# Windowed attention: 64 stationary columns instead of 128 in one of two probability-value matmuls

## The chip, the cores and the metric

The kernel runs on one core of a Trainium2 chip. The metric is the device time of one execution in microseconds. All times below are of the kernel before the change.

## The reference, cut to what matters

Two batches of 2048 tokens with 256 features go through a first attention with a window, then a second block with another attention and a mixture of experts. The change lies in the first attention:

```python
q = (x @ Wq).reshape(B, S, H, Dh)          # H = 16 heads, Dh = 64
k = (x @ Wk).reshape(B, S, H, Dh)
v = (x @ Wv).reshape(B, S, H, Dh)
scores = jnp.einsum('bihd,bjhd->bhij', q, k) * scale
allowed = (j <= i) & (j >= i - W)          # W = 64
scores = jnp.where(allowed[None, None, :, :], scores, jnp.finfo(scores.dtype).min)
attn = jax.nn.softmax(scores, axis=-1)
out = jnp.einsum('bhij,bjhd->bihd', attn, v).reshape(B, S, H * Dh)
return out @ Wo
```

## The kernel before

**Split numbers.** TensorE multiplies in a reduced 32-bit format (fp32r). To keep nearly full precision, each operand is held as a high part (rounded to fp32r, written by the scalar engine, ACT) and a low part (the rest, subtracted by the vector engine, DVE). A product is then the sum high x high + high x low + low x high; the product of two low parts is mostly left out.

**Values.** `v_st` holds the values as [128 keys, 5 blocks, 16 heads, 128 columns]. For each head, columns 0 to 63 are the high parts of its 64 features and columns 64 to 127 their low parts. So one matmul with 128 stationary columns of `v_st` gives in PSUM partitions 0 to 63 the product with the high parts and in partitions 64 to 127 that with the low parts.

**Probabilities times values.** The function `pv` (L792) does this for one head `hd` of one pair of heads `i`, and one chunk of 512 queries. The keys lie in five blocks (`BLOCKS`, L336), which meet 64, 192, 192, 192 and 128 query columns. For each block there are two matmuls into the same bank `b_o`: one moves the high parts of the transposed probabilities (`pT[..][0]`), the other the low parts (`pT[..][1]`). That makes ten matmuls in a call, and each has its own load of the stationary columns. Afterwards ACT copies partitions 64 to 127 of `b_o` to `half` (L471) and DVE adds partitions 0 to 63 and `half` (L577).

**Order of the work.** The tokens go in eight chunks of 512 (four for each batch), and a chunk in eight slots `w`, one per pair of heads. Each engine has its own list, written out by hand, of what it does in a slot. In slot `w` TensorE (PE) projects the keys and the queries of pair `w` (`pk`, `pq`, L736), makes the scores of pair `w - 1` (L778), transposes the probabilities of pair `w - 2` (L788, L789) in four parts, and does the two `pv` calls of pair `w - 3` and the output projection of pair `w - 4` (L811); `values` (L755) comes once or twice in some slots. `pv(i, 0)` stands ahead of `pq`, and `pv(i, 1)` near the end of the slot. So there are 2 x 8 x 8 = 128 calls of `pv`.

The scores use 64 rows of the array: the matmul of head 0 reads partitions 0 to 63, that of head 1 partitions 64 to 127, alternately. All other matmuls here use 128 rows and 128 columns.

Between chunks and slots there is other work on the same engines: DVE adds the output projection of the chunk before to the residual `wa_xr` (L620, L623) mostly in slot 4, and TensorE's `out_proj` of pair 0 waits for it; GpSimd (POOL) normalises the probabilities (L398) and modulates the next chunk's tokens `wa_xa` (L389, L391) in slots 5 and 6; in slot 7 TensorE transposes these tokens (`h_transposes`, L765), and the first projection of the next chunk waits for their low parts `wa_hTlo`. Waits are on semaphores and name no width.

Of the kernel before, what the change touches and what calls it, by code (L numbers as in the profile page):

```python
# [21 lines left out]
P = 128  # L22
# [15 lines left out]
DH = 64  # L38
WIN = 64
HP = H1 // 2  # L40
# [126 lines left out]
def windowed_attention(nc, sems, A, x1, mv2):  # L167

    with ExitStack() as ctx:
# [95 lines left out]
        v_st = sb("v_st", [P, CT + 1, H1, P], F32R)  # L265
# [15 lines left out]
        b_t, b_o = bank("b_t"), bank("b_o")  # L281
# [443 lines left out]
        def _(pe):  # L725
# [66 lines left out]
            def pv(need, i, hd):  # L792
                need("tlo", CT * (i + 1))
                need("oa", 2 * i + hd)
                if i % 4 == 0 and hd == 0:
                    need("vlo", CT * (i // 4 + 1))
                    need("vhalo", 16 * (i // 4 + 1))
                for j, (at, n, to) in enumerate(BLOCKS):
                    for w in range(2):
                        x = nc.tensor.matmul(b_o[:, to:to + n], v_st[:, j, 2 * (i % HP) + hd, :],  # L800
                                             pT[i % 2][w][:, hd, at:at + n], start=(j == 0 and w == 0),
                                             stop=(j == CT and w == 1), skip_group_check=True)
                x.then_inc(S["pv"], 1)
# [16 lines left out]
            def slot(need, nxt, g, w, live, more):  # L820
# [6 lines left out]
                if live(w - 3):  # L827
                    pv(need, w - 3, 0)
# [17 lines left out]
                if live(w - 3):  # L846
                    pv(need, w - 3, 1)
# [1236 lines left out]
```

## Time and profile before

| | |
|---|---|
| median of 3 runs | 2331.79 us (2331.2 to 2334.47) |
| profiled execution (its span from first to last instruction) | 2332.0 us |
| TensorE matmuls (PE) busy | 2047.4 us, 88% |
| TensorE weight loads (PEld) busy | 1778.9 us, 76% |
| VectorE (DVE) busy | 1668.4 us, 72% |
| ScalarE (ACT) busy | 1464.0 us, 63% |
| GpSimd (POOL) busy | 871.5 us, 37% |

The first attention runs to about 950 us, the second to about 1900, the experts from there to the end. Each matmul of the program appears twice: as a LDWEIGHTS under PEld (the load of the stationary columns, which overlaps PE) and as a MATMUL under PE. The records of neighbouring instructions overlap, so the pace of a stream is read from the distance between starts and not from a record's length. "128*128 128x192" is rows by columns of the stationary operand, then the moving operand.

### The profile page before, as it was taken

To read this page: it belongs to the slowest core of one execution; us is meant where nothing else is said; L and a number is where in the kernel's file an instruction comes from. 1 tells how busy PE (TensorE), PEld (TensorE's weight loads), DVE (VectorE), ACT (ScalarE), POOL (GpSimd) and SP (SyncE) were. 2 spreads that over 40 slices of the span, in tenths; PEclk is the share of its full clock that TensorE was granted. 3 is DMA by queue.
4 is the path that set the end of the run, shared out by engine and by line. 5 is a ranking of instruction groups with operands and counts; after the bars stand their busy time and mean duration, and the time that the engine had idled before them with its cause. 6 is when DMAs were issued, how large, how long until landed. Compare 5 with 4: busy or idle time off the path is not lost. (4 is left out here: it accounts for less than half of the span.)

```text
span 2332.0 us, 48690 instructions
## 1 busy us (share of the span) xinstructions
PE 2047.4 (88%) x13983; PEld 1778.9 (76%) x13983; DVE 1668.4 (72%) x4189; ACT 1464.0 (63%) x3617; POOL 871.5 (37%) x1569
## 2 busy tenths in 40 slices
PE   2899999999889899379999999899999968699997
PEld 1677777777777788368989888688888867588776
DVE  3567677767676776478888886688888857444668
ACT  2576676666667666248888885587888843245442
POOL 2243424333342433005544542155454523550505
PEclk7899999999999999699999999999999975899999
DMA  3100000000000000430000000000000012153625
GB/s 121 28 15 15 24 14 24 23 17 20 19 19 19 23 6 19 172 126 1 0 0 0 0 0 0 1 1 0 0 0 0 0 61 68 73 167 111 195 93 161
DMA packets 66377, 95.42 MB, mean 41 GB/s; under 512 B 7472, under 2 KB 56496, under 8 KB 66096
## 3 DMA queue, kind: packets, MB, share of 16 engines
q1 hardware_dynamic: 60080, 76.97, 10.3%
q0 software_dynamic: 6144, 16.79, 2.2%
q8 instruction: 50, 0.82, 0.1%
q14 instruction: 103, 0.84, 0.1%
HBM read 51.00 MB, written 38.54 MB: 38 GB/s over the span
## 5 line engine op out<-in xcount | busy, mean ns | idle before, releaser
L398 POOL TENSOR_SCALAR wa_prob<-wa_prob,wa_rinv 128x192 f32<-128x192 f32 x512 | 243.4, 491 | 545.9 <-DVE wa_rinv L567 545.8
L1098 ACT CAST la_pThi<-la_b_t 128x512 fp32r<-128x512 f32 x512 | 293.0, 588 | 139.7 <-PE la_b_t L1414 131.7
L1169 DVE TENSOR_TENSOR la_pTlo<-la_b_t,la_pThi 128x512 fp32r<-128x512 f32 x520 | 346.7, 684 | 44.4 <-ACT la_pThi L1098 41.9
L1037 POOL TENSOR_SCALAR la_prob<-la_prob,la_rinv,la_level 128x1024 f32<-128x1024 f32 x256 | 305.8, 1205 | 76.7 <-DVE la_rinv L1280 76.7
L1271 DVE TENSOR_REDUCE la_nmax<-la_b_s 128x1 f32<-128x1024 f32 x256 | 311.2, 1216 | 21.8 <-PE la_b_s L1403 21.7
L1414 PE MATMUL la_b_t<-la_ident,la_prob 128*128 128x128 f32 x2048 | 304.6, 277 | 11.6 <-DVE la_pTlo L1169 5.3
L1111 ACT ACTIVATE la_prob<-la_b_s,la_nmax 128x1024 f32<-128x1024 f32 x256 | 288.4, 1127 | 7.3 <-DVE la_nmax L1271 5.3
L1414 PEld LDWEIGHTS la_b_t<-la_ident,la_prob 128*128 128x128 f32 x2048 | 236.0, 141 | 63.0 <-DVE la_pTlo L1169 35.8
L1423 PE MATMUL la_b_o<-la_pThi,la_v_st 128*128 128x256 f32 x1024 | 271.1, 298 | 0.0
L1423 PE MATMUL la_b_o<-la_pTlo,la_v_st 128*128 128x256 f32 x1024 | 255.3, 282 | 0.0
L1403 PE MATMUL la_b_s<-la_khi,la_q_now 128*128 128x512 f32 x512 | 219.5, 429 | 13.9 <-ACT la_prob L1111 13.9
L458 ACT ACTIVATE wa_prob<-wa_prob,wa_nmax 128x192 f32<-128x192 f32 x512 | 229.3, 452 | 2.5 <-DVE wa_nmax L559 2.3
L1403 PE MATMUL la_b_s<-la_klo,la_q_now 128*128 128x512 f32 x512 | 203.1, 397 | 0.0
L1423 PEld LDWEIGHTS la_b_o<-la_pThi,la_v_st 128*128 128x128 f32 x1024 | 195.1, 191 | 2.7
L1423 PEld LDWEIGHTS la_b_o<-la_pTlo,la_v_st 128*128 128x128 f32 x1024 | 194.9, 190 | 2.6
L559 DVE CUSTOM_DVE_ANT_0 wa_prob<-wa_b_s,wa_mask 128x192 f32<-128x192 f32 x512 | 160.1, 349 | 38.9 <-PE wa_b_s L778 38.2
L788 PE MATMUL wa_b_t<-wa_ident,wa_prob 128*128 128x128 f32 x512 | 135.3, 290 | 13.1 <-issue 12.8
L1031 POOL TENSOR_TENSOR la_part<-la_rsum,la_level 128x2 f32<-128x2 f32 x128 | 25.2, 197 | 303.3 <-ACT la_level L1119 303.3
L536 DVE TENSOR_TENSOR wa_pT0lo<-wa_b_t,wa_pT0hi 128x384 fp32r<-128x384 f32 x128 | 70.9, 554 | 93.8 <-ACT wa_pT0hi L465 93.7
L536 DVE TENSOR_TENSOR wa_pT1lo<-wa_b_t,wa_pT1hi 128x384 fp32r<-128x384 f32 x128 | 71.1, 556 | 92.4 <-ACT wa_pT1hi L465 92.1
L789 PE MATMUL wa_b_t<-wa_ident,wa_prob 128*128 128x128 f32 x512 | 128.8, 278 | 0.0
L778 PEld LDWEIGHTS wa_b_s<-wa_kk,wa_qq 64*128 64x128 f32 x1536 | 99.5, 194 | 36.0 <-issue 33.0
(318 smaller groups left out, 5420.2 us busy)
## 6 DMA issues: line engine op xcount, KB each, us to landing
x_sorted<-la_zeros SPq DMA_DIRECT2D x10, 1024.0 KB, 10.8
ex_arena<-x_sorted SPq DMA_DIRECT2D x80, 128.0 KB, 2.3
y_sorted<-ex_arena SPq DMA_DIRECT2D x80, 128.0 KB, 1.7
ex_arena<-in_experts SPq DMA_DIRECT2D x9, 768.0 KB, 4.2
wa_xa<-in_x SPq DMA_DIRECT2D x8, 512.0 KB, 5.2
wa_v_st<-wa_v_st SPq DMA_DIRECT2D x16, 256.0 KB, 3.0
wa_xr<-in_x SPq DMA_DIRECT2D x8, 512.0 KB, 3.9
x_scratch<-wa_xr SPq DMA_DIRECT2D x8, 512.0 KB, 2.7
```

Source lines behind the costliest of these rows:

```text
L398: x = nc.gpsimd.tensor_scalar(p, p, rinv[:, r, hd:hd + 1], 1.0, ALU.mult, ALU.mult)
L458: x = nc.scalar.activation(p, p, ACT.Exp, bias=nmax[:, n % RING, hd:hd + 1], scale=-1.0, accum_out=rsum[:, n % RING, hd:hd + 1])
L536: nc.vector.tensor_tensor(out, source, hi.bitcast(F32), ALU.subtract).then_inc(S[sem], 1)
L559: x = nc.vector.tensor_tensor_reduce(prob[:, n % RING, hd, WIN:], b_s[hd][:, SW * (t % 2):SW * (t % 2) + KW], m, -float(DH) ** -0.5, 3.4e3 ...
L1037: nc.gpsimd.tensor_scalar(p, p, rinv[:, h:h + 1], level[:, h, j:j + 1], ALU.mult, ALU.mult).then_inc(S["pn"], 1)
L1098: nc.scalar.copy(pT[0][:, 4 * j:4 * j + 4, h % 2, :], b_t[j % 2][:].rearrange("p (k n) -> p k n", k=4)).then_inc(S["thi"], 1)
L1111: nc.scalar.activation(prob[:, h, HALF * j:HALF * j + HALF], b_s[:, 2 * j:2 * j + 2, :].rearrange("p a n -> p (a n)"), ACT.Exp, bias=nmax[ ...
L1169: return nc.vector.tensor_tensor(out, psum, hi.bitcast(F32), ALU.subtract)
L1271: nc.vector.tensor_reduce(nmax[:, h, j:j + 1], b_s[:, 2 * j:2 * j + 2, :].rearrange("p a n -> p (a n)"), AX.X, ALU.max, negate=True).then_ ...
L1403: x = nc.tensor.matmul(b_s[:, j, :], q_now[:, h, :], kk[w][:, 512 * j:512 * j + 512], start=(w == 0), stop=(w == 1))
L1414: x = nc.tensor.transpose(b_t[j % 2][:, P * (k % 4):P * (k % 4) + P], prob[:, h, P * k:P * k + P], ident[:])
L1423: x = nc.tensor.matmul(b_o[:, 0:2 * P], v_st[:, k, :], pT[w][:, k, :, :].rearrange("p h n -> p (h n)"), start=(k == 0 and w == 0), stop=(k ...
```

## The change

The second matmul of each block, which moves the low parts of the probabilities, takes only the first 64 stationary columns of `v_st` (the high parts of the values) and writes only partitions 0 to 63 of `b_o`. The product of low parts by low parts, which the kernel before had in partitions 64 to 127, is left out of the sum. The first matmul of each block, the number of instructions and all waits are as before.

```diff
                 for j, (at, n, to) in enumerate(BLOCKS):
-                    for w in range(2):
-                        x = nc.tensor.matmul(b_o[:, to:to + n], v_st[:, j, 2 * (i % HP) + hd, :],
+                    for w, wide in ((0, P), (1, DH)):
+                        x = nc.tensor.matmul(b_o[0:wide, to:to + n], v_st[:, j, 2 * (i % HP) + hd, 0:wide],
                                              pT[i % 2][w][:, hd, at:at + n], start=(j == 0 and w == 0),
                                              stop=(j == CT and w == 1), skip_group_check=True)
```

## Rows read from the trace of the kernel before

**Rows 1.** The page: busy us, share of the span, instructions, by engine.

```profile
PE 2047.4 (88%) x13983; PEld 1778.9 (76%) x13983; DVE 1668.4 (72%) x4189; ACT 1464.0 (63%) x3617; POOL 871.5 (37%) x1569
```

**Rows 2.** Busy by stretch: slot 0 of chunks 1 and 3, slots 4, 5, 7 of 3.

```profile
core 0: us, PE busy (x) PEld busy (x) DVE busy (x) ACT busy (x) POOL busy (x), PEclk, DMA share, GB/s
157.72:169.35 11.63, 11.63 (x90) 10.13 (x91) 7.00 (x26) 6.11 (x18) 4.09 (x10) 1.00 0.03 6
377.46:390.58 13.12, 13.12 (x90) 11.16 (x91) 7.02 (x27) 6.10 (x18) 4.08 (x10) 0.87 0.02 6
428.83:446.04 17.21, 13.32 (x94) 11.48 (x92) 12.98 (x42) 8.91 (x27) 4.60 (x10) 0.90 0.08 31
446.04:457.64 11.60, 11.60 (x93) 10.12 (x92) 9.10 (x32) 8.70 (x27) 4.29 (x10) 1.00 0.00 0
469.26:486.63 17.37, 11.75 (x95) 9.84 (x94) 11.20 (x38) 11.92 (x36) 7.10 (x14) 1.00 0.14 40
```

**Rows 3.** Waits of PE in chunk 3: us in total, times, longest.

```profile
PE wa_b_wo L811 <- DVE wa_xr L623: 3.1, 1, 3.1
PE wa_b_x L736 <- DVE wa_hTlo L536: 2.7, 1, 2.7
PE wa_b_x L765 <- DVE wa_qq L536: 1.8, 1, 1.8
PE wa_b_x L736 <- DVE wa_v_st L536: 1.3, 1, 1.3
PE wa_b_x L765 <- POOL wa_xa L391: 1.1, 1, 1.1
```

**Rows 4.** Line L800, one of its four tile pairs: duration ns min/median/max.

```profile
L800 PEld LDWEIGHTS wa_b_o<-wa_pT0hi,wa_v_st x320: 186/192/333, 94.7 to 936.2; 128*128 128x128 f32 x160
L800 PE MATMUL wa_b_o<-wa_pT0hi,wa_v_st x320: 192/273/507, 94.7 to 936.3; 128*128 128x192 f32 x96, 128*128 128x64 f32 x32, 128*128 128x128 f32 x32
```

**Rows 5.** Timeline of one call of pv: start us, us, engine, line.

```profile
405.01 0.19 PEld L800 LDWEIGHTS wa_b_o<-wa_pT1hi,wa_v_st 128*128 128x128 f32 x1
...
405.54 0.28 PE L800 MATMUL wa_b_o<-wa_pT1hi,wa_v_st 128*128 128x192 f32 x1
...
405.65 0.28 PE L800 MATMUL wa_b_o<-wa_pT1lo,wa_v_st 128*128 128x192 f32 x1
...
406.01 0.19 PEld L800 LDWEIGHTS wa_b_o<-wa_pT1lo,wa_v_st 128*128 128x128 f32 x1
```

**Rows 6.** Timeline of PE: transposes, then scores, then the output projection.

```profile
407.85 0.27 PE L788 MATMUL wa_b_t<-wa_ident,wa_prob 128*128 128x128 f32 x1
407.96 0.27 PE L789 MATMUL wa_b_t<-wa_ident,wa_prob 128*128 128x128 f32 x1
408.16 0.91 PE L778 MATMUL wa_b_s<-wa_kk,wa_qq 64*128 64x192 f32 x12
409.00 0.39 PE L811 MATMUL wa_b_wo<-wa_wohi,wa_oThi 128*128 128x256 f32 x1
409.23 0.28 PE L811 MATMUL wa_b_wo<-wa_wolo,wa_oThi 128*128 128x256 f32 x1
...
410.31 0.28 PE L811 MATMUL wa_b_wo<-wa_wolo,wa_oThi 128*128 128x256 f32 x1
```

**Rows 7.** Timeline of PE: matmuls that move 512 columns, in a projection.

```profile
402.75 0.63 PE L736 MATMUL wa_b_x<-wa_hTlo,wa_wqkvhi 128*128 128x512 f32 x2
...
403.22 0.63 PE L736 MATMUL wa_b_x<-wa_hThi,wa_wqkvlo 128*128 128x512 f32 x2
```

**Rows 8.** Busy by stretch, columns as in rows 2: inside slots 4 and 7.

```profile
429.62:439.74 10.12, 6.28 (x52) 4.84 (x50) 9.89 (x32) 6.47 (x19) 4.31 (x10) 0.99 0.00 1
471.74:477.34 5.60, 4.58 (x38) 3.76 (x36) 5.19 (x22) 4.58 (x14) 5.24 (x10) 1.00 0.01 3
```

**Rows 9.** Line L778, columns as in rows 4.

```profile
L778 PE MATMUL wa_b_s<-wa_kk,wa_qq x1536: 266/271/527, 73.4 to 923.4; 64*128 64x192 f32 x192
```

## The prediction

> **What bounds the kernel now.** I read the page's busy line first: over the whole span the tensor engine's matmuls are busy 88%, the vector engine 72%, the scalar engine 63% [rows 1]. An average over three stages does not say where a shorter weight load pays, so the second view is the busy time by stretch inside the first attention, the only stage that the change touches. There the work goes in slots, one pair of heads each, eight to a chunk of 512 tokens. Slot 5 of chunk 3 lasts 11.60 us and PE is busy for all of it, DVE for 9.10; slot 0 is PE busy throughout too [rows 2]. Slots 4 and 7 are different: 17.21 and 17.37 us with PE busy 13.32 and 11.75 [rows 2]. The third view, PE's waits over that same chunk, gives the pauses: 3.1 us for wa_xr, 2.7 for wa_hTlo, 1.8 for wa_qq, 1.3 for wa_v_st, 1.1 for wa_xa, 10.0 together [rows 3]. Everywhere else PE sets the time, so a shorter PE instruction there moves the end.
>
> What does PE do inside L800? The call writes ten pairs of load and matmul. There are 320 loads on each of four lines of the view, so 1280 loads in 128 calls, and as many matmuls [rows 4]. In one call the ten loads start from 405.01 to 406.01, nine steps in 1.00 us, 0.111 each, and the matmuls of 192 columns follow the same step (405.54, 405.65) [rows 5]. The step stays the same whether the matmuls between the loads move 64, 128 or 192 columns. A pace that does not depend on the moving width is the load's, not the matmul's.
>
> What would the matmul's own pace be? Matmuls of 256 columns start every 0.12 us (409.23 to 410.31, nine steps, 1.08 us), those of 512 every 0.235 (402.75 to 403.22, two steps) [rows 6, 7]. The line through both is 0.00045 us a column, which gives 0.091 us for 192 columns, 0.063 for 128 and 0.034 for 64. So for 192 columns only about 0.02 us of each load sticks out past its neighbour.
>
> **The change part by part.** It removes no instruction, adds none, moves none, and changes no wait or semaphore. It halves the stationary columns of the second matmul of each of five pairs, 5 x 128 = 640 loads. The scalar engine's copy of partitions 64 to 127 and the vector engine's sum read what they did before, at the same size, so they cost nothing more or less.
>
> *The narrow load.* No row has a load of fewer than 128 columns in this type. The bounds are 0.111 (it costs what the wide one does) and half of that, 0.056. Because the pace did not move with the matmul's width, I take it to be the shifting in of columns and choose 0.056. By the Trainium skill, "TensorE: Matmul & The Clock Gate", section LDWEIGHTS, a load takes its columns divided by 1.2 per ns, 107 ns for 128 and 53 ns for 64; the trace agrees for 128 (0.111 between starts [rows 5]) and the sum below would be nearly the same by it.
>
> *One pair, then one call.* A load can run under the matmul before it, so each leg lasts as long as the longer of the two. Before, a pair is 0.222. After, the leg with the narrow load is the matmul's own pace if that is longer than 0.056, and the leg with the wide load stays 0.111. For 192 columns: 0.091 + 0.111 = 0.202, a gain of 0.020, three times a call. For 128: 0.063 + 0.111, a gain of 0.048. For 64: 0.056 + 0.111, a gain of 0.055. Together 0.060 + 0.048 + 0.055 = 0.163 us a call, and 128 calls give 20.9 us. The unknown is the 192-column leg: at the 2.4 GHz of a full clock it cannot be under 0.080 (0.031 gained, 0.196 a call, 25.1 us in all), and with the 0.02 that the 512-column step has over 213 ns it is 0.100 (0.011 gained, 0.136 a call, 17.4 us).
>
> *What reaches the end.* Sixteen calls to a chunk, two to a slot. In slot 4 the vector engine runs almost without a break from 429.62 to 439.74 (busy 9.89 us of 10.12), where it finishes wa_xr, for which PE then waits [rows 8, 3]; the call inside that stretch, pv(1, 0), ends earlier for nothing. In slot 7 GpSimd's work from 471.74 to 477.34 (busy 5.24 us of 5.60) does the same to pv(4, 0) [rows 8], and PE's pause for wa_xa grows. In the other pauses PE waits for a chain that starts from its own last result (values to scalar to vector and back; pv(4, 1) to its sum and then wa_hTlo), so what is saved before them is passed on. That leaves 14 of 16: 20.9 x 14/16 = 18.3 us, with 15.2 and 22.0 at the ends above. If only slots that are PE busy throughout pass it on (0, 1, 3, 5, 6: ten of sixteen) it is 11 to 16; if every call does, up to 25. The stages after it do not change.
>
> The profiled span is 2332.0 us, 0.2 over the median of the runs, so 2332 - 18 = 2314.
>
> **The rivals.** *The narrow load drains the array.* The score matmuls at L778 use 64 rows of the array, their neighbours 128, and the trace shows what the switch costs: transposes start every 0.11 us (407.85, 407.96), but the first score follows 0.20 after (408.16); the twelve scores, six pairs, take 0.91 less the last record's 0.271, 0.64 us for five steps, which is 0.09 more than five of 0.11; then L811 starts 0.20 after the last pair and its next one 0.23 after that, where 0.12 is its step [rows 6, 9]. That is 0.18 to enter and 0.20 to leave, 0.19 a switch. If 64 columns count as another shape just as 64 rows do, each call has ten such switches, 1280 in all, 243 us, 213 with the covered calls taken out; less the gain that is some 190, 2525 us. This one decides the sign: at a switch price of 0.016 us (18.3 over 1120) the gain is gone. For it: the operands ask for exactly half the array's width, alternating each time. Against it: the scores are placed at partitions 0 and 64, two at once side by side (six pairs, twelve instructions), whereas the narrow matmul has nothing beside it and writes from partition 0. I give it 0.13. The Trainium skill, "TensorEngine Tiling (Array Packing)", Key Properties, says that changing the tiling mode, not just the tile, drains the engine; by it the time would be this rival's if 64 columns make a mode of 128 x 64, and the trace agrees with it for rows.
>
> *The load is not shorter.* If the pace of 0.111 is a fixed price per pair, nothing changes: 2332. For it: the record of a load is 0.19 long, so 0.08 of it is not columns. Against it: a fixed price would not be this near to that of the 256-column matmul. 0.08.
>
> *The clock takes part of it back.* Slot 0 lasts 11.63 us at a granted clock of 1.00 and 13.12 at 0.87 [rows 2]: after PE's pause at the end of slot 7 the clock falls from 2.4 to 1.2 GHz for a while, and after that for wa_xr in slot 4 (0.90) too. Each fall costs 1.5 us. With PE done earlier the pause of 1.3 us for wa_v_st could bring a third to each of seven chunks, 10.5 us, and 2324 would be left. For it: two of the pauses grow by 0.16 each. Against it: the matmuls themselves become denser, and a pause that does not grow has not brought a fall so far. 0.07.
>
> **How the numbers follow.** Forecast 0.72, drain 0.13, load not shorter 0.08, clock 0.07. About 0.2% (4.7 us) is what a measurement of this kernel can tell from no change. Faster: 0.72 + 0.07 less a little for a pass-through smaller than thought, 0.78. Same: 0.09. Slower: 0.13. The range leaves out the drain, and takes in the load that is not shorter: 2303 (25 passed on, and a few falls of the clock fewer) to 2333. The likeliest case alone is 2306 to 2321.
>
> **What the changed profile would show.** The matmuls of 64 stationary columns in a group of their own at L800, their loads some 0.05 us shorter in record (0.14 for 0.19); starts of a 192-column pair 0.20 apart for 0.22; slot 5 at 11.60 - 2 x 0.163 = 11.3 us, slots 4 and 7 shorter by one call's worth only; the waits for wa_xr and wa_xa longer by 0.16. If the loads before and behind a narrow one start late, with PE idle under "issue", it is the drain. If the narrow load's neighbours still keep 0.111, it is the second rival. A third fall of the granted clock in a chunk is the last.

## The result

The changed kernel takes 2311.93 us (median of 6 runs, 2307.28 to 2324.99), the kernel before 2333.3 (6 runs, 2331.2 to 2338.64). The ratio is 0.9914, with a 95% interval from 0.9894 to 0.9933: some 21 us faster, and the forecast was 2314. The profiled execution has a span of 2307.7 us, 24.3 under that of before.

The page's busy line, which answers to [rows 1]:

```profile
PE 2015.2 (87%) x13983; PEld 1747.0 (76%) x13983; DVE 1665.1 (72%) x4189; ACT 1456.9 (63%) x3617; POOL 868.8 (38%) x1569
```

The number of instructions is the same, and PE and PEld are 32 us less busy each (a part of that is the clock, see below). Line L800, two of its four tile pairs, now in two shapes (duration ns min/median/max, the other columns as in [rows 4]):

```profile
L800 PEld LDWEIGHTS wa_b_o<-wa_pT1hi,wa_v_st x320: 186/189/338, 105.5 to 918.7; 128*128 128x128 f32 x160
...
L800 PEld LDWEIGHTS wa_b_o<-wa_pT1lo,wa_v_st x320: 133/138/231, 105.6 to 918.8; 128*64 128x64 f32 x160
```

One call of `pv` on the timeline, which answers to [rows 5]; the four rows are the matmuls of 192 columns in the middle of the call:

```profile
395.86 0.26 PE L800 MATMUL wa_b_o<-wa_pT1lo,wa_v_st 128*64 128x192 f32 x1
395.95 0.28 PE L800 MATMUL wa_b_o<-wa_pT1hi,wa_v_st 128*128 128x192 f32 x1
396.06 0.25 PE L800 MATMUL wa_b_o<-wa_pT1lo,wa_v_st 128*64 128x192 f32 x1
396.15 0.27 PE L800 MATMUL wa_b_o<-wa_pT1hi,wa_v_st 128*128 128x192 f32 x1
```

From a wide matmul to the narrow one after it the start is 0.11 us (395.95 to 396.06), from the narrow to the wide one 0.09 (396.06 to 396.15); the pair takes 0.20 where it took 0.22. None of these matmuls waits for a drain of the array.

Busy time by stretch (columns as in [rows 2]): slots 0, 4, 5 and 7 of chunk 3, then slot 0 of chunk 1.

```profile
369.83:381.43 11.60, 11.34 (x90) 9.80 (x91) 6.73 (x27) 5.93 (x18) 4.07 (x10) 1.00 0.04 10
418.69:435.77 17.08, 13.11 (x93) 11.27 (x91) 12.98 (x42) 8.72 (x27) 4.58 (x10) 0.90 0.08 32
435.77:447.04 11.27, 11.27 (x94) 9.77 (x92) 9.02 (x32) 8.58 (x27) 4.26 (x10) 1.00 0.00 0
458.38:475.65 17.27, 11.47 (x96) 9.51 (x94) 11.21 (x38) 11.99 (x37) 7.06 (x14) 1.00 0.13 41
...
154.47:169.83 15.36, 15.36 (x90) 13.11 (x91) 7.06 (x26) 5.92 (x18) 4.07 (x10) 0.71 0.01 2
```

Slot 5 went from 11.60 to 11.27 us, 0.33 for two calls. Slots 4 and 7 lost 0.13 and 0.10 alone. The whole chunk, from the start of its slot 0 to that of the next, went from 109.17 us (377.46 to 486.63) to 105.82 (369.83 to 475.65), 3.35 us. Slots 1 to 7 together went from 96.05 us (390.58 to 486.63) to 94.22 (381.43 to 475.65): 1.83 us. Slot 0 lost 1.52. Its clock was at 0.87 of full before and is at 1.00 now, and that alone is worth 1.49 us, by chunk 1 of the kernel before, where slot 0 takes 11.63 us at 1.00 [rows 2]. The 0.33 us that its two calls save nearly vanish in a new pause: PE is busy for 11.34 us of 11.60 and waits 0.3 us for wa_nmax, which the vector engine writes (L559). In the kernel before it was busy throughout this slot. In chunk 1 the clock went the other way: slot 0 lasts 15.36 us at 0.71.

PE's waits in that chunk, which answer to [rows 3]:

```profile
PE wa_b_x L736 <- DVE wa_hTlo L536: 5.4, 2, 2.7
PE wa_b_wo L811 <- DVE wa_xr L623: 3.1, 1, 3.1
PE wa_b_x L765 <- DVE wa_qq L536: 1.8, 1, 1.8
PE wa_b_x L736 <- DVE wa_v_st L536: 1.3, 1, 1.3
PE wa_b_x L765 <- POOL wa_xa L391: 1.2, 1, 1.2
...
PE wa_b_s L778 <- DVE wa_nmax L559: 0.3, 1, 0.3
```

The two waits for wa_hTlo are the one ahead of this chunk's slot 0 and the one ahead of the next chunk's, 2.7 us each as before.

The granted clock over the profiled execution of the kernel before:

```profile
core 0: 2332.0 us, clock 0.938
```

and of the changed kernel:

```profile
core 0: 2307.7 us, clock 0.941
```

The six executions of the changed kernel go from 2307.28 us at 0.942 to 2324.99 at 0.933. A lower clock costs at most (1 - clock) x span, where PE never pauses; 0.009 x 2315 is 20.8 us, and the runs are 17.7 apart, in the order of their clocks. So most of the scatter goes with the clock, and for each kernel below I also give the median of time less (1 - clock) x span, called "at full clock".

It takes out too much, since a clock that is low while PE pauses costs nothing. In the profiled execution of the kernel before it takes out 144 us; the clock is at 1.2 GHz for 288 us there, and PE is busy for only 169 of them, so at most 84.5 us are lost. The excess is larger where the clock is lower: e9 below does some 1 to 4 us more work than the kernel before, by the slots, and comes out 9.6 us under it. So the figure is of use between kernels of nearly the same clock, and for e5, e8, e9 and e10 it is off by some us to more than 10. For the kernel before it is 2189.6, 2190.4, 2189.0 and 2188.6 in the four comparisons, for the changed one 2171.6: 17 to 19 less.

The slots give an estimate that does not need it. Chunk 3 gained 1.83 us in slots 1 to 7, and slot 0 gained 0.03 at full clock (11.63 to 11.60), or 0.33 where PE does not wait for wa_nmax. Eight chunks like it make 15 to 17 us, where the sum of the prediction gave 18.3. The other 7 to 9 of the 24.3 us by which the profiled execution is shorter are then the clock.

### The profile page after: what moved, and what is told of

It reads as the page before. It is cut to its first block and busy times, and to the rows that moved or that the text cites. A ratio compares the mean times of both kernels' runs of the same rounds, so it can differ in the third digit from the quotient of the medians.

```text
span 2307.7 us, 48690 instructions
## 1 busy us (share of the span) xinstructions
PE 2015.2 (87%) x13983; PEld 1747.0 (76%) x13983; DVE 1665.1 (72%) x4189; ACT 1456.9 (63%) x3617; POOL 868.8 (38%) x1569
## 3 DMA queue, kind: packets, MB, share of 16 engines
q1 hardware_dynamic: 60080, 76.97, 10.3%
## 5 line engine op out<-in xcount | busy, mean ns | idle before, releaser
L1414 PE MATMUL la_b_t<-la_ident,la_prob 128*128 128x128 f32 x2048 | 303.4, 277 | 11.5 <-DVE la_pTlo L1169 5.0
L1414 PEld LDWEIGHTS la_b_t<-la_ident,la_prob 128*128 128x128 f32 x2048 | 235.7, 141 | 62.8 <-DVE la_pTlo L1169 35.9
L559 DVE CUSTOM_DVE_ANT_0 wa_prob<-wa_b_s,wa_mask 128x192 f32<-128x192 f32 x512 | 159.9, 348 | 41.1 <-PE wa_b_s L778 21.2
L1730 POOL DMA_INDIRECT ex_xa<-y_sorted,ex_row x64 | 63.5, 992 | 167.5 <-PE ex_b_x L1926 68.5
```

The costliest lines, as they stand in the source:

```text
L559: x = nc.vector.tensor_tensor_reduce(prob[:, n % RING, hd, WIN:], b_s[hd][:, SW * (t % 2):SW * (t % 2) + KW], m, -float(DH) ** -0.5, 3.4e3 ...
L1414: x = nc.tensor.transpose(b_t[j % 2][:, P * (k % 4):P * (k % 4) + P], prob[:, h, P * k:P * k + P], ident[:])
```

## The experiments

All times are medians, with the ratio to the kernel before as run beside it (2333.0, 2334.3, 2334.2 and 2334.6 us in the four comparisons). Slot 5, which PE fills and where no fall of the clock lies, shows what two calls of `pv` cost.

| run | time | range | ratio (95%) | slot 5 | clock | at full clock, against before |
|---|---|---|---|---|---|---|
| before | 2333.0 | 2327.7 to 2341.1 | | 11.60 | 0.938 | |
| e1, edges | 2327.5 | 2325.1 to 2335.5 | 0.9978 (0.9963 to 0.9992) | 11.40 | 0.935 | -13.3 |
| e2, middle | 2322.7 | 2316.8 to 2325.6 | 0.9949 (0.9929 to 0.9968) | 11.46 | 0.939 | -8.5 |
| e3, grouped | 2310.8 | 2309.1 to 2315.2 | 0.9908 (0.9876 to 0.9940) | 11.25 | 0.939 | -19.8 |
| e4, 96 columns | 2321.2 | 2316.7 to 2326.1 | 0.9947 (0.9929 to 0.9965) | 11.35 | 0.937 | -14.9 |
| e5, all 64 | 2312.5 | 2307.8 to 2318.5 | 0.9911 (0.9889 to 0.9934) | 11.02 | 0.930 | -41.3 |
| e6, second attention too | 2312.9 | 2310.0 to 2313.5 | 0.9905 (0.9888 to 0.9923) | 11.26 | 0.940 | -18.6 |
| e7, late output projection | 2292.9 | 2288.2 to 2298.8 | 0.9812 (0.9789 to 0.9835) | 11.27 | 0.942 | -28.9 |
| e8, 32 columns | 2323.1 | 2320.2 to 2325.4 | 0.9947 (0.9926 to 0.9967) | 11.18 | 0.930 | -30.2 |
| e9, ten matmuls more | 2344.6 | 2339.3 to 2347.5 | 1.0038 (1.0024 to 1.0053) | 13.58 | 0.930 | -9.6 |
| e10, five matmuls more | 2327.7 | 2325.0 to 2330.0 | 0.9972 (0.9962 to 0.9982) | 12.42 | 0.936 | -10.5 |
| e11, order of slot 7 | 2276.0 | 2270.9 to 2279.0 | 0.9746 (0.9729 to 0.9764) | 11.31 | 0.941 | -47.1 |
| e12, e11 with 128 columns | 2299.5 | 2298.2 to 2303.8 | 0.9853 (0.9836 to 0.9869) | 11.63 | 0.940 | -27.8 |

**Which blocks gain.** e1 and e2 divide the change.

```diff
-                    for w, wide in ((0, P), (1, DH)):
+                    for w, wide in ((0, P), (1, DH if j in (0, CT) else P)):   # e1
+                    for w, wide in ((0, P), (1, P if j in (0, CT) else DH)):   # e2
```

> Narrow (64 columns) only for the blocks that move 64 and 128 columns; the three of 192 keep 128. By the leg theory (each leg lasts as long as the longer of load and matmul, 0.111 wide load, 0.056 narrow, 0.091 for 192 columns) a call gains 0.048 + 0.055 = 0.103 us, 11.5 us over 112 calls that count; slot 5 at 11.60 - 0.21 = 11.4 us. Rival, the gain seen in the changed kernel is mostly a fall of the clock that no longer comes in slot 0: then the time follows whether that fall is there, 1.5 us for each of seven chunks, about 2321 to 2323 without it and up to 11 us more or less by that alone, whatever the calls gain.

> Narrow only for the three blocks of 192 columns; those of 64 and 128 keep 128. Leg theory: 3 x 0.020 = 0.060 us a call, 6.7 us over 112 calls, slot 5 at 11.48 us. Rival (a narrow load saves its own 0.055 wherever it stands): 3 x 0.055 = 0.165 a call, 18.5 us, slot 5 at 11.27 us. Clock rival: 10 us more or less by the fall in slot 0.

Slot 5 in e1, then in e2 (busy by stretch):

```profile
442.21:453.61 11.40, 11.40 (x94) 9.91 (x91) 9.03 (x32) 8.65 (x27) 4.26 (x10) 1.00 0.00 0
```

```profile
440.43:451.89 11.46, 11.46 (x93) 9.97 (x92) 9.04 (x32) 8.68 (x27) 4.26 (x10) 1.00 0.00 0
```

Two narrow loads a call gain 0.20 in a slot, three beside 192 columns only 0.14: 0.10 and 0.07 a call, forecast 0.103 and 0.060. The rival that each narrow load saves its own 0.055 (11.27 for e2) is out. The totals do not follow: e1, with the larger saving, is only 5.5 us under the kernel before (11.5 forecast) at a clock of 0.935, and e2, with the smaller one, 10.3 (6.7 forecast) at 0.939.

**A price for changing the width.** e3 puts the five wide matmuls first and then the five narrow ones.

```diff
-                for j, (at, n, to) in enumerate(BLOCKS):
-                    for w, wide in ((0, P), (1, DH)):
+                for w, wide in ((0, P), (1, DH)):
+                    for j, (at, n, to) in enumerate(BLOCKS):
```

> The changed kernel with the ten matmuls of a call in another order: the five wide ones, then the five narrow ones, so 2 changes of width in a call instead of 10. Leg theory: the same sum, so the same time as the changed kernel within 3 us and slot 5 within 0.1 us of 11.27. Rival (a change of width has a price of its own, small enough to leave a gain): at 0.02 us a change 8 x 0.02 x 112 = 18 us faster than the changed kernel, slot 5 at 10.95 us.

2310.8 us against 2311.9, slot 5 at 11.25 against 11.27. Two changes of width a call cost the same as ten: the rival is out. The Trainium skill, "TensorEngine Tiling (Array Packing)", Key Properties, has a drain for a change of tiling mode. For rows the trace agrees [rows 6, 9]; 64 stationary columns written from partition 0 on are not such a change here.

**Does the load go by columns?** e4 takes 96, e8 takes 32 columns for the low parts.

```diff
-                    for w, wide in ((0, P), (1, DH)):
+                    for w, wide in ((0, P), (1, 96)):   # e4
+                    for w, wide in ((0, P), (1, 32)):   # e8
```

> 96 stationary columns for the low parts of the probabilities instead of 64 (a part of the product of low parts by low parts is in the sum again). Load by columns: 0.083 us. Leg theory: the 192-column legs stay at 0.091 (0.060 a call), the 128- and 64-column legs are 0.083 (0.028 each), 0.116 a call, 13.0 us; slot 5 at 11.37 us. Rival (96 columns count as the whole array, 0.111): no gain at all, 2332. Clock rival as in the others, 10 us either way.

> 32 stationary columns for the low parts of the probabilities instead of 64 (half of the features get no low part). Load by columns: 0.028 us. Leg theory: all three widths are then the matmul's own, 0.060 + 0.048 + 0.077 = 0.185 us a call, 20.7 us over 112 calls, 2.4 us more than the changed kernel; slot 5 at 11.23 us. Rival (a load has a floor near 0.056): the changed kernel's time.

The loads of e4, then of e8 (duration ns min/median/max):

```profile
L800 PEld LDWEIGHTS wa_b_o<-wa_pT1lo,wa_v_st x320: 160/165/280, 105.6 to 935.6; 128*96 128x96 f32 x160
```

```profile
L800 PEld LDWEIGHTS wa_b_o<-wa_pT1lo,wa_v_st x320: 107/111/173, 105.7 to 937.7; 128*32 128x32 f32 x160
```

The shortest records are 186 ns for 128 columns, 160 for 96, 133 for 64 and 107 for 32: 26 or 27 ns for each 32 columns, on top of 80 that stay. By the Trainium skill, "TensorE: Matmul & The Clock Gate", section LDWEIGHTS, a load takes 1/1.2 ns a column; an estimate from that is 26.7 ns for 32 columns, and the trace agrees with the step. Slot 5 is 11.35 and 11.18, forecast 11.37 and 11.23. The load theory stands; yet e8 takes 2323 us, 11 more than the changed kernel, with less work. The next runs are about that.

**Twice the change.** In e5 the high parts' matmuls are narrow too. It leaves out the product of the high parts of the probabilities by the low parts of the values and adds the rest twice, so it serves for the time alone.

```diff
-                    for w, wide in ((0, P), (1, DH)):
+                    for w, wide in ((0, DH), (1, DH)):
...
-                nc.scalar.copy(half[:, hd, :], b_o[DH:P, :]).then_inc(S["oc"], 1)
+                nc.scalar.copy(half[:, hd, :], b_o[0:DH, :]).then_inc(S["oc"], 1)
```

> 64 stationary columns for both matmuls of each block, and the copy to half reads partitions 0 to 63 of the bank (the product of high parts of the probabilities by low parts of the values is left out, the rest is summed twice). Leg theory: every load is 0.056, so every leg is the matmul's own: 6 x 0.020 + 2 x 0.048 + 2 x 0.055 = 0.326 us a call, twice the change's, 36.5 us over 112 calls; slot 5 at 10.95 us, about 2295. Rival (other engines take over as the bound once PE is this much shorter): slots 1, 5, 6 stay above 11.1 us with PE below 98% busy in them.

Slots 0, 4, 5 and 7 of chunk 3 in e5:

```profile
365.13:377.43 12.30, 12.30 (x90) 10.27 (x91) 6.99 (x26) 5.70 (x18) 4.06 (x10) 0.88 0.03 8
414.01:431.45 17.44, 13.35 (x91) 11.37 (x91) 12.98 (x42) 8.45 (x27) 4.59 (x10) 0.80 0.08 31
431.45:442.47 11.02, 11.02 (x94) 9.47 (x92) 8.94 (x32) 8.43 (x28) 4.26 (x10) 1.00 0.00 0
453.81:471.01 17.20, 11.15 (x95) 9.18 (x94) 11.32 (x38) 11.94 (x38) 7.05 (x14) 0.98 0.15 41
```

Slot 5 is 11.02, forecast 10.95, PE busy all the time. Slot 6 (442.47 to 453.81, 11.34) did not move from the changed kernel's 11.34 (447.04 to 458.38). Slots 1 to 3 and 5 to 7 together take 76.14 us (377.43 to 414.01, 431.45 to 471.01), the changed kernel's 77.14: 1.00 less, where the twelve calls had another 1.96 due. So the rival, that other engines take over, has a part: about half of the further gain does not arrive, and which engine takes it is not shown. The clock took the rest: 0.930 over the execution, 0.80 in slot 4 and 0.88 in slot 0. The time is that of the changed kernel: 2312.5.

**The clock and the length of a chunk.** e9 and e10 give the changed kernel more work in slot 5, ten and five matmuls whose result is overwritten.

```diff
                 bank_free(need, "qlo", i)
+                for _ in range(10 if i == 5 else 0):   # e10: range(5 ...)
+                    nc.tensor.matmul(x_bank("qlo", i)[:], wqkv[0][:, 0, P * i:P * i + P], hT[0][:, 0, :], start=True, stop=True)
                 project(x_bank("qlo", i)[:], P * i).then_inc(S["pq"], 1)
```

> The changed kernel with ten matmuls of 512 columns more in slot 5, into the bank that the query projection then overwrites: 10 x 0.234 = 2.34 us of PE work a chunk, about what the narrow loads took out (14 x 0.163 = 2.28). Theory of the chunk's length (a chunk of the old length meets the clock in the old way): the fall of the clock in slot 0 comes back, slot 0 at 13.1 us, chunks of 109.2, the whole near 2332. Rival (the narrow loads themselves or the shorter slots keep the clock up): slot 0 stays at 11.6 to 11.7, chunks of 108.1, the whole near 2328 minus nothing more, that is 2311.9 + 7 x 2.34 + 2.3 = 2331 with the clock no lower; the two differ in slot 0 and in the half-speed time of the stage (61 us in the kernel before, 44 in the changed one), not much in the total.

> As the run with ten, with five: 1.17 us of PE work more a chunk. Calls alone: 8 x 1.17 = 9.4 us over the changed kernel, 2321. Theory of the chunk's length: a length between that of the kernel before and that of the changed one (106.9) is no steady one, so slot 0 differs from chunk to chunk, with falls in some. Rival (density): slot 0 at 11.6 to 11.7 in all, every chunk 106.9.

Slots 0, 4, 5 and 7 of chunk 3 in e9:

```profile
380.17:395.69 15.52, 15.52 (x91) 13.20 (x91) 7.07 (x26) 5.93 (x18) 4.06 (x10) 0.70 0.01 3
432.96:450.03 17.07, 13.09 (x92) 11.22 (x91) 12.99 (x42) 8.71 (x27) 4.58 (x10) 0.90 0.08 32
450.03:463.61 13.58, 13.58 (x103) 11.64 (x102) 9.04 (x32) 8.56 (x27) 4.26 (x10) 1.00 0.00 0
474.96:492.95 17.99, 12.20 (x96) 10.07 (x94) 11.21 (x38) 11.99 (x37) 7.06 (x14) 0.88 0.16 41
```

The work of e9 cost what it should, 2.31 us in slot 5, and eight times that is 18.5. The run is 32.7 us slower than the changed kernel. The low clock is back in slot 0 with the narrow loads in place, so the rival (the narrow loads keep the clock up) is out. But it is not back as in the kernel before: 15.52 us at 0.70 for 13.12 at 0.87, and low at the end of slot 7 as well, so the chunk is 112.78 us (380.17 to 492.95) and not 109.2. The theory of the chunk's length is right in that the same loads give another clock when the chunk is longer, and wrong in its number.

Slot 0 of chunks 2, 3 and 4 in e10:

```profile
261.54:275.90 14.36, 14.36 (x90) 12.34 (x91) 7.14 (x26) 5.92 (x18) 4.06 (x10) 0.76 0.06 12
371.27:384.04 12.77, 12.77 (x90) 10.84 (x91) 7.00 (x27) 5.93 (x18) 4.06 (x10) 0.87 0.03 7
479.94:494.30 14.36, 14.36 (x90) 12.34 (x91) 7.10 (x26) 5.93 (x18) 4.06 (x10) 0.76 0.06 12
```

Here slot 0 does differ from chunk to chunk, 14.36 us at 0.76 and 12.77 at 0.87 in turns, as was expected of a chunk length between the two; the rival had 11.6 to 11.7 in all. By the sum 2321 was due and 2327.7 came. Same pauses, same calls, another chunk length, another clock: after a pause of PE the granted clock goes from 2.4 to 1.2 GHz or it does not, and for a longer or a shorter while, and which of these it is changes with the length of the work around the pause.

**Filling the pauses.** e7 and e11 leave the changed kernel's work as it is and change TensorE's order. In e7 the output projection of slot 4, which waits for wa_xr, comes after the third transposes and the value projection.

```diff
-                if live(w - 4):
+                if live(w - 4) and w != 4:
                     out_proj(need, w - 4)
                 if live(w - 2):
                     transposes(need, w - 2, 2)
...
                 if live(w):
                     for n in VALUES[w][:1]:
                         values(need, n)
+                if live(w - 4) and w == 4:
+                    out_proj(need, w - 4)
```

> The changed kernel, with TensorE's output projection of pair 0 in slot 4 put behind the third transposes and the value projection of that slot, so that this work fills the pause for wa_xr (3.1 us) that also brings a fall of the clock. Theory of the pauses: 1.5 to 2 us of the pause are filled and the fall of the clock in slot 4 (1.5 us) may go: slot 4 at 13.5 to 15.5 us instead of 17.1, 14 to 25 us in all over seven chunks. Rival (the order only moves the pause: the vector engine's list sets slot 4's end): no change beyond 3 us.

e11 in addition:

```diff
-                if more and w == SLOTS - 1:
-                    h_transposes(need, nxt, 0)
                 if live(w - 4) and w != 4:
                     out_proj(need, w - 4)
                 if live(w - 2):
                     transposes(need, w - 2, 2)
                 if more and w == SLOTS - 1:
+                    h_transposes(need, nxt, 0)
+                    pv(need, w - 3, 1)
                     h_transposes(need, nxt, 1)
...
-                if live(w - 3):
+                if live(w - 3) and not (more and w == SLOTS - 1):
                     pv(need, w - 3, 1)
```

> The kernel with the late output projection in slot 4, and in slot 7 TensorE's output projection and third transposes ahead of the first transposes of the next chunk's tokens, and the second probability-value call between the two halves of those. Theory of the pauses: the pauses for wa_xa (1.4 us) and for wa_qq (2.0) are filled in part, slot 7 at 14.5 to 16.5 us instead of 17.25, 6 to 20 us faster than the run with the late output projection alone (2293). Rival (the vector engine's and GpSimd's lists set slot 7's end): no change beyond 3 us.

Slots 0, 4, 5 and 7 of chunk 3 in e11:

```profile
354.07:366.88 12.81, 12.81 (x90) 10.96 (x91) 6.88 (x27) 5.93 (x18) 4.08 (x10) 0.87 0.10 24
404.07:418.07 14.00, 11.96 (x94) 9.63 (x92) 12.90 (x42) 9.21 (x28) 4.60 (x10) 1.00 0.10 39
418.07:429.38 11.31, 11.31 (x92) 9.81 (x91) 9.12 (x32) 8.33 (x25) 4.27 (x10) 1.00 0.00 0
440.72:455.40 14.68, 11.41 (x95) 9.61 (x94) 11.22 (x38) 11.96 (x37) 7.09 (x14) 0.96 0.10 28
```

Slot 4 went from 17.08 to 14.00 us, slot 7 from 17.27 to 14.68, so the rivals of both runs (the lists of the other engines set the end) are out. e7 takes 2292.9 us, 19.1 under the changed kernel (14 to 25 forecast), and e11 2276.0, another 16.8 (6 to 20 forecast), 2.5% under the kernel before. By chunk 3 the two slots would give 7 x (3.08 + 2.59) = 39.7 us in seven chunks; e11 gains 35.9 on the changed kernel. The clock takes a little of it back in slot 0 (12.81 at 0.87), and in slot 4 of other chunks (14.81 us at 0.88 in chunk 2).

**The change on top of that.** e12 is e11 with `for w, wide in ((0, P), (1, P))`, as in the kernel before.

> Both changes of TensorE's order (slots 4 and 7) with all matmuls 128 columns wide, so the change of this case taken out of the run with both orders (2276.0, slot 5 11.28, slot 4 about 13.9 where no fall of the clock lies in it). Leg theory: slot 5 back at 11.6. Theory of the covered calls: in slots 4 and 7 the calls are no longer covered where the pauses are filled, so slot 4 is 0.33 us longer (two calls) and not 0.16, and the whole 20.9 us slower, 2297, the clock's part aside. Rival (the calls in slots 4 and 7 stay covered): 18.3 us, slot 4 0.16 longer.

Slots 0, 4, 5 and 7 of chunk 3 in e12:

```profile
362.90:378.70 15.80, 15.80 (x90) 13.53 (x91) 7.08 (x27) 6.10 (x18) 4.09 (x10) 0.71 0.08 20
416.95:430.93 13.98, 12.11 (x93) 9.91 (x91) 12.89 (x42) 9.12 (x28) 4.61 (x10) 1.00 0.10 39
430.93:442.56 11.63, 11.63 (x92) 10.13 (x91) 9.12 (x32) 8.47 (x25) 4.28 (x10) 1.00 0.00 0
454.17:468.94 14.77, 11.68 (x95) 9.95 (x94) 11.20 (x38) 11.88 (x36) 7.10 (x14) 0.96 0.10 33
```

The narrow loads bring 23.5 us here (2299.5 to 2276.0), and 19.3 at full clock (27.8 against 47.1). My expectation for the slots failed: slot 4 is 13.98 wide and 14.00 narrow, slot 7 differs by 0.09. The vector engine is busy 12.89 of slot 4's 13.98 us; both calls of that slot are covered now, and not, as I had thought, neither. The rival, one of them covered and slot 4 0.16 longer, failed there too. Slots 1 to 7 of chunk 3 take 90.24 us in e12 (378.70 to 468.94) and 88.52 in e11 (366.88 to 455.40), 1.72 apart. With 0.33 for slot 0, eight chunks make an estimate of 16 us for the loads, less than the rival's 18.3 and my 20.9; the rest of the 23.5 is the clock, as in slot 0 of this chunk, at 0.71 in e12 and 0.87 in e11.

**Where the load does not stick out.** e6 makes the same edit in the second attention, whose matmuls move 256 columns.

```diff
-                    for w in range(2):
-                        x = nc.tensor.matmul(b_o[:, 0:2 * P], v_st[:, k, :], pT[w][:, k, :, :].rearrange("p h n -> p (h n)"),
+                    for w, wide in ((0, P), (1, DH)):
+                        x = nc.tensor.matmul(b_o[0:wide, 0:2 * P], v_st[:, k, 0:wide], pT[w][:, k, :, :].rearrange("p h n -> p (h n)"),
...
```

> The changed kernel with the same edit in the second attention too (1024 loads of 64 instead of 128 columns, each beside matmuls that move 256 columns; the product of low parts by low parts is left out there too). Leg theory: a 256-column matmul has a pace of 0.118 to 0.120 us, longer than the wide load's 0.111, so nothing is gained there: the changed kernel's time within 3 us. Rival (a narrow load saves its 0.055 anyway): 1024 x 0.055 = 56 us faster. Rival (price of a change of width): slower than the changed kernel.

```profile
L1423 PEld LDWEIGHTS la_b_o<-la_pTlo,la_v_st x1024: 132/136/139, 1041.3 to 1868.3; 128*64 128x64 f32 x171
L1423 PE MATMUL la_b_o<-la_pTlo,la_v_st x1024: 277/280/285, 1041.4 to 1868.5; 128*64 128x256 f32 x171
```

```profile
1404.64 0.28 PE L1423 MATMUL la_b_o<-la_pTlo,la_v_st 128*64 128x256 f32 x1
1404.76 0.28 PE L1423 MATMUL la_b_o<-la_pThi,la_v_st 128*128 128x256 f32 x1
1404.88 0.28 PE L1423 MATMUL la_b_o<-la_pTlo,la_v_st 128*64 128x256 f32 x1
```

1024 loads are 50 ns shorter and nothing is gained: 2312.9 us against 2311.9. The matmuls start every 0.12 us, the pace of 256 moving columns in the kernel before [rows 6], so it is not another engine that covers a gain. A load that ends under its matmul is free already. It is the same edit, beside a longer matmul.

## Why the prediction was right, and where it was not

*The pace is the load's, and the load goes by columns.* Right: the shortest records step by 26 or 27 ns for 32 columns (e4, e8), and with 256 moving columns the gain is nil (e6).

*0.163 us a call, of it 0.060 for the three blocks of 192 columns.* Right: slot 5 shows 0.165 a call, e1 0.10 and e2 0.07 for the parts (forecast 0.103 and 0.060). The straight line through the paces of 256 and 512 columns, 0.091 for 192, was the term to doubt. It held.

*14 of 16 calls reach the end.* Somewhat too many. For slots 1 to 7 of a chunk the prediction had 12 calls, 1.96 us, and chunk 3 shows 1.83. Slot 4 is 0.13 shorter and slot 7 0.10, where one call's worth, 0.16, was forecast for each; slot 6 is 0.27 shorter (11.61 to 11.34), where two calls have 0.33. The wait for wa_xr did not grow by 0.16, it stayed at 3.1; that for wa_xa grew by 0.1. And slot 0 was counted in full, while in chunks 2 to 6 of the changed kernel, where its clock is full, PE pauses there for 0.25 to 0.69 us; only in chunk 7 does it last 11.28 us without a pause. The wait for wa_nmax stood in no term. So the loads bring 15 to 17 us by the slots, and not 18.3. With the other order of e11 and e12 both calls of slot 4 are covered, so how many calls are covered is a matter of the order and not only of the pauses; that the vector engine's list covers them is argued from its 12.89 busy us of 13.98.

*The clock.* This step failed. I had a third fall to a chunk as a rival and nothing in the forecast itself. In the profiled execution slot 0's low clock is gone in chunk 3, 1.49 us, but chunk 1 has a longer one (15.36 at 0.71). Over an execution the clock is 0.933 to 0.942, worth some 18 us, as much as the whole change. In the median it is a little above that of before (0.9395 for 0.938), and the 21 us measured are, by the estimate from the slots, 15 to 17 of the loads and some 4 to 6 of the clock. That the two together came out near the forecast of 18 is in part luck. In e8 and e5 the clock went the other way: of the 20.7 and 36.5 us forecast 11.2 and 21.8 arrived, at a clock of 0.930. Slot 5 bears out the loads' saving in both; in e5 about half of the second step is lost to other engines besides.

*The drain.* Excluded, by the pairs of 0.20 and by e3. The switch in the trace from which I had priced it is of another kind: 64 rows, two matmuls side by side.

What stays open: why the clock falls after one pause and not after another of the same length. e9 and e10 show that it changes with the length of the work between pauses while the loads stay the same; they do not give the rule, and my number for e9 (109.2 us a chunk) was wrong.

## What to carry to other kernels

Look at the distance between starts: where it does not change with the moving width, the stationary load sets it, and fewer stationary columns help by the part of the load that sticks out past the matmul, no more (0.02 us at 192 moving columns, 0.055 at 64, nothing at 256). Judge such a change by a stretch that the engine fills and that has a full clock, not by the total, which a few falls of the clock can hide or double. And first look at what PE waits for: putting work that was ready into two pauses gave 36 us, the narrow loads 21, both with the clock's part in them.

## What the runs showed of the hardware

- A load of 32-bit weights has 80 ns that stay and 0.83 ns a column (186, 160, 133 and 107 ns for 128, 96, 64 and 32). Only the columns count for the pace.
- 64, 96 or 32 stationary columns, written from partition 0, alternate with 128 without a price; for 64 rows after 128 the estimate from the starts is 0.18 us to enter and 0.20 to leave [rows 6, 9].
- The granted clock can fall after a pause of PE or stay, with the same pauses and loads: slot 0 is 11.60 us at 1.00 in the changed kernel, and 15.52 at 0.70 with ten matmuls more in slot 5 (e9).
- Less work can take longer: e8 has shorter loads than the changed kernel and needs 11 us more, at a clock of 0.930 for 0.940.
